# Preparing the keys of a cross-attention kernel: element-wise work one chunk later, maxima four chunks behind, weight loads in three groups

### What is the reference?

```python
def _L0_xattn_ref(Q, K, V, mask, Wq, bq, Wk, bk, Wv, bv, Wo, bo):
    q = _split_heads(Q @ Wq + bq)
    k = _split_heads(K @ Wk + bk)
    v = _split_heads(V @ Wv + bv)
    logits = jnp.einsum('bhqd,bhkd->bhqk', q, k) / jnp.sqrt(jnp.float32(DEPTH))
    logits = logits + mask * -1000000000.0
    attn = jax.nn.softmax(logits, axis=-1)
    ctx = jnp.einsum('bhqk,bhkd->bhqd', attn, v)
    ...
    return ctx @ Wo + bo

x = x + _L0_xattn_ref(_layernorm(x), ctx_1024, ctx_1024, mask, ...)
x = x + _L0_ffn_ref(_layernorm(x), ...)      # 31 experts, top 3, and a shared one
x = x + _L1_xattn_ref(_layernorm(x), ctx_1024, ...)
x = x + _L1_ffn_ref(_layernorm(x), ...)      # 32 experts, top 1, and a shared one
```

### What does the change do?

- In the preparation loop VectorE takes, in step s, `rest_of_keys` of chunk s-1 and `split_keys` of chunk s-2 (before: s+1 and s), and ScalarE casts chunk s-2 (before: s-1), ahead of the copy of a context chunk instead of behind it.
- `max_pair` and `maxima` run four chunks behind the keys (LAG) instead of two. The loop holds 9 steps of `max_pair` instead of 11, and the second loop 8 instead of 6, among which the 13 chunks of values are dealt out: two each in the first four steps and the last, one in the others. The softmax shift has place 10 instead of 8 in the order of PSUM use; it stays behind the same step of the maxima (m = 14).
- The eight loads of weights and biases have three semaphores: the keys' two first, the queries' two, the other four. Each reader waits for its own group.
- The first piece of the context is 4 tiles instead of 16 (pieces of 4, 12, 16 and 18 tiles).
- The mask's two transposes go into banks 5 and 6, ahead of the turn of the queries; the query matmuls into those banks wait until the mask has been split, and both halves of the queries are split ahead of any work on keys.

```diff
-SHIFT0 = 8
+SHIFT0 = 10
+LAG = 4
+CONTEXT_PIECES = [(0, 4), (4, 16), (16, 32), (32, FULL)]
...
             turn_ctx(0)
             turn_ctx(1)
-            pe.wait_ge(S["w_loaded"], 128)
+            pe.wait_ge(S["wk_loaded"], 32)
             keys(0)
             turn_ctx(2)
+            pe.wait_ge(S["mask_least"], 1)
+            pe.transpose(ps[:, 5, 0:P], small[:, 0:1].to_broadcast([P, P]), ident[:, :])
+            pe.transpose(ps[0:KT, 6, 0:P], maskp[:, :], ident[:, :]).then_inc(S["mask_turned"], 1)
             pe.wait_ge(S["xn_ready"], 1)
             turn(pe, xn, 3)
+            pe.wait_ge(S["wq_loaded"], 32)
+            pe.wait_ge(S["maskparts_ready"], 1)
             for half in range(2):
...
-            pe.wait_ge(S["mask_least"], 1)
-            pe.transpose(ps[:, 3, 0:P], small[:, 0:1].to_broadcast([P, P]), ident[:, :])
-            pe.transpose(ps[0:KT, 4, 0:P], maskp[:, :], ident[:, :]).then_inc(S["mask_turned"], 1)
             for c in range(1, STEPS):
                 keys(c)
                 if c + 2 < STEPS:
                     turn_ctx(c + 2)
-                if c == 2:
-                    pe.wait_ge(S["maskparts_ready"], 1)
+                if c == LAG:
                     pe.wait_ge(S["qparts_ready"], 2)
-                if c >= 2:
-                    max_pair(c - 2, 0)
-                    max_pair(c - 2, 1)
+                if c >= LAG:
+                    max_pair(c - LAG, 0)
+                    max_pair(c - LAG, 1)
...
-            for m in range(STEPS - 2, AHEAD):
+            pe.wait_ge(S["w_loaded"], 64)
+            c = 0
+            for m in range(STEPS - LAG, AHEAD):
                 max_pair(m, 0)
                 max_pair(m, 1)
-                c = 2 * (m - STEPS + 2)
-                values(c)
-                values(c + 1)
-                if c + 2 == SHIFT0:
+                for _ in range(2 if m < STEPS or m == AHEAD - 1 else 1):
+                    values(c)
+                    c += 1
+                if c == SHIFT0:
                     turn_shift(0)
-            values(STEPS - 1)
...
-            for s in range(1, STEPS + 1):
+            for s in range(1, STEPS + 2):
                 if s < STEPS:
                     copy_keys(s)
+                if s >= 2:
+                    cast_keys(s - 2)
                 if s + 2 < STEPS:
                     copy_context(s + 2)
-                cast_keys(s - 1)
...
-            dve.wait_ge(S["w_loaded"], 128)
-            rest_of_keys(0)
+            dve.wait_ge(S["wq_loaded"], 32)
             split_queries(0)
-            for s in range(STEPS):
-                if s + 1 < STEPS:
-                    rest_of_keys(s + 1)
-                split_keys(s)
-                if s == 0:
-                    split_queries(1)
+            split_queries(1)
+            for s in range(1, STEPS + 2):
+                if s <= STEPS:
+                    rest_of_keys(s - 1)
                 if s >= 2:
-                    maxima(s - 2, 0)
-                    maxima(s - 2, 1)
+                    split_keys(s - 2)
+                if s >= LAG:
+                    maxima(s - LAG, 0)
+                    maxima(s - LAG, 1)
...
-            for m in range(STEPS - 2, MAX_STEPS):
+            for m in range(STEPS + 2 - LAG, MAX_STEPS):
                 maxima(m, 0)
                 maxima(m, 1)
```

More of the change, by code:

```diff
@@ L234, in build_program @@
         names = """ident_done tail_zeroed mask_padded qones_ready slots_ready zeros_ready diag_ready diag_stored ones_ready values_ready sel_ready
-        x_loaded w_loaded mask_loaded mask_turned mask_least maskparts_ready mr_stored
+        x_loaded wk_loaded wq_loaded w_loaded mask_loaded mask_turned mask_least maskparts_ready mr_stored
         ffn_w_loaded chain var_ready std_ready xn_ready turn_ready turn_copied ctxT_ready ctxT_copied k_ready
@@ L283, in load_context @@
                 sp.dma_start(c_nat[:, a:b, :], context_rows[:, a:b, :]).then_inc(done, 16)
-            load_context(0, 16, ctx_loaded[0])
+            load_context(*CONTEXT_PIECES[0], ctx_loaded[0])
+            load_context(*CONTEXT_PIECES[1], ctx_loaded[1])
             sp.wait_ge(S["diag_stored"], 16)
@@ L292, in _ @@
               .then_inc(S["mask_loaded"], 16)
-            for i in range(1, 4):
-                load_context(16 * i, min(16 * i + 16, FULL), ctx_loaded[i])
+            for i in range(2, 4):
+                load_context(*CONTEXT_PIECES[i], ctx_loaded[i])
             sp.wait_ge(S["tail_zeroed"], 1)
@@ L360, in _ @@
                 if n == PASSES - 2:
-                    for i in range(4):
-                        load_context(16 * i, min(16 * i + 16, FULL), ctx_again)
+                    for a, b in CONTEXT_PIECES:
+                        load_context(a, b, ctx_again)
                     sp.dma_start(c_nat[0:KEY_TAIL, FULL, :], context_tail).then_inc(ctx_again, 16)
@@ L439, in _ @@
             pool.wait_ge(S["x_loaded"], 16)
-            pool.wait_ge(S["w_loaded"], 128)
+            pool.wait_ge(S["w_loaded"], 64)
             pool.tensor_tensor(res[:, :, :], x_nat[:, :, :],
@@ L544, in turn_ctx @@
                     pe.wait_ge(S["ctxT_copied"], s - 1)
-                if s % 4 == 0:
-                    pe.wait_ge(ctx_loaded[s // 4], 16 if s < 12 else 32)
+                for i, (a, b) in enumerate(CONTEXT_PIECES):
+                    if a == s * STEP_TILES:
+                        pe.wait_ge(ctx_loaded[i], 32 if b == FULL else 16)
                 if s == STEPS - 1:
@@ L941, in _ @@
         def _(act):
-            loads = [(w_q[:, :], wq), (cols[:, 0:1], col(bq)), (w_k[:, :], wk), (cols[:, 1:2], col(bk)), (w_v[:, :], wv),
-                     (w_o[:, :], wo), (bv_row[:, :], row(bv)), (bo_row[:, :], row(bo))]
-            for dst, src in loads:
+            act.dma_start(w_k[:, :], wk).then_inc(S["wk_loaded"], 16)
+            act.dma_start(cols[:, 1:2], col(bk)).then_inc(S["wk_loaded"], 16)
+            act.dma_start(w_q[:, :], wq).then_inc(S["wq_loaded"], 16)
+            act.dma_start(cols[:, 0:1], col(bq)).then_inc(S["wq_loaded"], 16)
+            for dst, src in [(w_v[:, :], wv), (w_o[:, :], wo), (bv_row[:, :], row(bv)), (bo_row[:, :], row(bo))]:
                 act.dma_start(dst, src).then_inc(S["w_loaded"], 16)
@@ L983, in _ @@
             copy_context(1)
-            act.wait_ge(S["w_loaded"], 128)
+            act.wait_ge(S["wk_loaded"], 32)
             copy_keys(0)
@@ L1193, in _ @@
             dve.wait_ge(S["mask_turned"], 1)
-            link(dve.tensor_reduce(small[:, 3:4], ps[:, 3, 0:P], AX.X, ALU.min))
+            link(dve.tensor_reduce(small[:, 3:4], ps[:, 5, 0:P], AX.X, ALU.min))
             link(dve.tensor_scalar(small[:, 1:2], small[:, 3:4], -1.0, None, ALU.mult))
             link(dve.tensor_scalar(small[:, 2:3], small[:, 1:2], -0.5, None, ALU.is_gt))
-            link(dve.tensor_scalar(mask_f, ps[0:KT, 4, 0:P], small[0:KT, 1:2], MASK_FILL, ALU.add, ALU.mult))
+            link(dve.tensor_scalar(mask_f, ps[0:KT, 6, 0:P], small[0:KT, 1:2], MASK_FILL, ALU.add, ALU.mult))
             split(mask_f, mask_r, mask_parts[:, 0, :], mask_parts[:, 1, :], mask_parts[:, 2, :])\
```

### What did one profiled run look like?

One profiled execution on the slowest core, in us unless ns is written; L12 is line 12 of the kernel. 1 busy time (PEld: TensorE's weight loads), 2 busy tenths in 40 slices (PEclk: granted clock), 3 DMA queues, 4 the chain that ended last, 5 costly groups with the idle time before them and its releaser, 6 DMA issues.

```text
span 1908.0 us, 29207 instructions
## 1 busy us (share of the span) xinstructions
PE 1743.7 (91%) x9718; PEld 723.8 (38%) x9718; DVE 1305.7 (68%) x1784; ACT 1150.8 (60%) x2312; POOL 96.7 (5%) x309
## 2 busy tenths in 40 slices
PE   3579999999999999999999999998699899998495
PEld 1242222222222222222222322222466577777353
DVE  3467888788888888888888888871466555554453
ACT  2237777777777777777777777778344466663131
POOL 1000000000000000000000000000000000000232
PEclk8669999999999999999999999999699899998698
DMA  3013202102012022021020120003011000000275
GB/s 99 13 26 35 22 3 24 16 10 22 11 16 22 3 23 22 2 24 18 8 22 12 14 22 4 3 1 124 17 36 39 6 1 0 0 0 1 89 230 155
DMA packets 55779, 57.08 MB, mean 30 GB/s; under 512 B 12505, under 2 KB 52009, under 8 KB 53801
## 3 DMA queue, kind: packets, MB, share of 16 engines
q1 hardware_dynamic: 47475, 46.85, 13.2%
q0 software_dynamic: 2432, 6.30, 1.1%
q10 hardware_dynamic: 5760, 2.49, 0.5%
HBM read 31.67 MB, written 6.44 MB: 20 GB/s over the span
## 4 chain that ended last, share of the span: by engine, by line
PE 83%; issue 5%; DVE 4%; ACT 4%; SPq 2%; DMA 1%; POOL 0%; ACTq 0%; POOLq 0%; DVEq 0%
PE ps L652 21%; PE ps L645 20%; PE ps L577 18%; PE ps L780 4%; PE ps L799 4%; PE ps L742 3%; PE ps L719 3%; PE ps L788 2%; ACT probs L1026 1%; PE ps L664 1%; PE ps L558 1%; DVE step_max L1229 1%; PE ps L589 1%; SPq L262 1%; DMA bo_row<-in_L_xattn_bo_dram 1%
## 5 line engine op out<-in xcount | busy, mean ns | idle before, releaser
L1229 DVE TENSOR_REDUCE step_max<-ps 128x2 f32<-128x1024 f32 (+1 forms) x832 | 963.4, 1200 | 224.0 <-PE ps L577 223.9
L1026 ACT ACTIVATE probs<-ps 128x512 f32<-128x512 f32 x1632 | 843.7, 604 | 300.1 <-PE ps L645 300.1
L577 PE MATMUL ps<-kbufs,qbufs 75*128 75x512 bf16 (+1 forms) x1664 | 499.2, 382 | 50.8 <-DVE step_max L1229 36.4
L645 PE MATMUL ps<-qbufs,kbufs 78*128 78x512 bf16 x1632 | 502.3, 383 | 7.3 <-ACT probs L1026 5.5
L652 PE MATMUL ps<-probs,v 128*9 128x512 f32 x3264 | 435.9, 596 | 0.0
L645 PEld LDWEIGHTS ps<-qbufs,kbufs 78*128 78x128 bf16 x1632 | 124.0, 96 | 543.7 <-ACT probs L1026 413.3
L577 PEld LDWEIGHTS ps<-kbufs,qbufs 75*128 75x128 bf16 x1664 | 161.9, 98 | 214.7 <-issue 57.1
L1365 DVE COPY probs<-ps 128x512 f32<-128x512 f32 (+1 forms) x104 | 69.7, 671 | 92.1 <-PE ps L788 92.1
L799 PE MATMUL ps<-kbufs,probs 128*128 128x128 f32 (+1 forms) x816 | 109.9, 278 | 0.1
L1079 ACT COPY k_parts<-ps 128x512 f32<-128x512 f32 (+1 forms) x104 | 59.1, 569 | 81.4 <-PE ps L780 80.6
L652 PEld LDWEIGHTS ps<-probs,v 128*9 128x9 f32 x3264 | 49.4, 88 | 154.9 <-ACT probs L1026 128.2
(11 more groups left out here) (217 smaller groups left out, 948.5 us busy)
## 6 DMA issues: line engine op xcount, KB each, us to landing
kbufs<-k_parts SPq DMA_DIRECT2D x45, 306.0 KB
kbufs<-in_ctx_dram SPq DMA_DIRECT2D x6, 1024.0 KB, 10.4
v<-L_ffn_routed_gate_w_dram SPq DMA_DIRECT2D x40, 128.0 KB, 3.0
v<-n_L_ffn_routed_up_w_dram SPq DMA_DIRECT2D x40, 128.0 KB, 3.7
v<-L_ffn_routed_down_w_dram POOLq DMA_DIRECT2D x40, 128.0 KB, 3.9
kbufs<-in_L_ffn_We_dram SPq DMA_DIRECT2D x62, 64.0 KB, 1.8
xs_sorted<-zeros SPq DMA_DIRECT2D x1, 2560.0 KB, 16.7
y_sorted<-kbufs SPq DMA_DIRECT2D x5, 512.0 KB, 4.6
```

What stands on the lines that cost most here:

```text
L577: last = pe.matmul(ps[:, 3 + t, 0:w], qbuf[n % 3][0:ROW_SHIFT, t * P:(t + 1) * P], kbuf[h % 3][0:ROW_SHIFT, s * BANK:s * BANK + w], start= ...
L645: pe.matmul(ps[:, place % RING_BANKS, :], kbuf[(n // 2) % 3][0:ROWS, t * P:(t + 1) * P], qbuf[n % 3][0:ROWS, :], start=True, stop=True).th ...
L1026: act.activation(probs[:, u % SLOTS, :], ps[:, place % RING_BANKS, :], ACT.Exp, scale=SCALE)\
L1229: dve.tensor_reduce(step_max[:, n % 2, 2 * pair:2 * pair + 2, s], ps[:, 3 + 2 * pair:5 + 2 * pair, 0:w], AX.X, ALU.max)\
```

### How long did it take before?

| | before |
|---|---|
| time, median of 3 runs | 1906.32 us (1906.27 to 1907.12) |
| the profiled execution: its own time, span | 1909.6 us, 1908.0 us |
| busy: TensorE, VectorE, ScalarE | 91%, 68%, 60% of the span |
| chain of waits: TensorE, VectorE, ScalarE | 83%, 4%, 4% of the span |
| granted TensorE clock, mean | 0.945 |

### Faster or slower?

Run time went down by 2.4%.

The changed kernel takes 1860.36 us (median of 4 runs, 1858.83 to 1861.22) against 1906.3 us: a ratio of 0.9757, 95% interval 0.974 to 0.9774, so 45.9 us less. The profiled execution after took 1861.22 us, its span is 1859.6 us.

The account below looks back on a forecast made before the run. The prediction took one ring through three engines to bound a preparation chunk, no engine being full. 43 us saved in the loop, 2 to 3 lost behind it and 1 or 2 gained at the start made 42 off: 1864 us, between 1856 and 1874.

Parts of the forecast that it names:

- a ring through three engines: Preparation loop: maxima, matmuls, copy, subtractions and cast wait on one another; putting the element-wise work off breaks this, 43 us saved.
- 4.3 us a chunk: Preparation loop after the change: a chunk lasts as long as its fullest engine, VectorE 3.7 us, with some hand-over.
- the forecast of 38.7: Preparation loop: nine steps make 38.7 us instead of eleven in 81.7, 43 us saved.
- The second loop: Loop behind the preparation loop: eight steps of maxima instead of six, 21 to 22 us against 19.3, 2 to 3 lost.
- The start: Ahead of the preparation loop: early loads end a wait until 16.44 us, partly offset by the new order, 1 or 2 us gained.
- The way to a slower kernel: Preparation loop: a chunk's three key DMAs come late and hold every step at 9.5 us, giving about 1914 us.
- the 42 forecast: Whole kernel: the sum of the forecast's terms, 42 us off, with the passes unchanged.
- the first loop's term: Preparation loop: 43 us saved, from nine steps in 38.7 us instead of eleven in 81.7.
- the 1864: Whole kernel: the expected time in us, between 1856 and 1874.

### Why was the prediction right?

**The main cause: a ring through three engines was broken by giving each hand-over a chunk of time.** Before, a chunk of the preparation took 8.1 us in its steady part, though VectorE had only 3.7 us of work in it: maxima, max matmuls, key matmul, copy out of PSUM, subtraction, cast, subtraction and the next maxima stood one behind the other, and one subtraction alone waited 43.0 us in nine chunks for ScalarE's copy. One chunk on the chain of waits of the kernel before:

```profile
57.00 1.04 PE ps L577 x2
58.04 1.72 PE ps L558 x2
59.78 0.69 ACT probs L972
...
61.52 0.53 ACT k_parts L979
62.07 0.69 DVE k_parts L1220
62.76 1.15 DVE step_max L1229
...
65.09 1.03 PE ps L577 x2
```

From one pair of max matmuls (L577) to the same pair of the next chunk are 65.09 - 57.00 = 8.09 us, through the key matmul (L558), ScalarE's copy (L972) and cast (L979), VectorE's second subtraction (L1220) and its maxima (L1229). The forecast named the first subtraction between copy and cast; here ScalarE's copy of a context chunk, 0.59 us from 60.94 on, stands on the chain in its place, and the change took the cast out from behind that copy too. After the change the subtraction's wait is 0.0, VectorE is busy in 20.86 of 20.86 us, and a chunk takes 3.48 us. Of the 48.4 us between the two profiled spans, 49.8 come from this loop, 1.9 from the start, 3.7 go back in the loop behind it; the 32 passes of the attention and all behind them take 1766.95 us before and 1766.55 after. By the profiles, 16.1 of the 49.8 come already when the maxima alone are moved four chunks behind (nine steps in 65.6 us instead of eleven in 81.7), and the other 33.7 when the element-wise work is put off as well (the nine steps in 31.9 us). The forecast put the gain there and named this cause.

**Both halves of the change are needed, and they do different things.** With the maxima four chunks behind but the element-wise work in its old order, a chunk still took 8.09 us, and the kernel 1896.23 us against 1907.82: 11.6 us less, with two of the eleven slow steps moved to the second loop. With the element-wise work put off but the maxima only two chunks behind, a chunk took 9.87 us and the kernel 1935.11 us against 1909.47, since TensorE's max matmuls then needed the very keys that VectorE had just split, and these had first to go through DMAs: 3.74 us from the split's end to the max matmuls, with the next key matmul, copy, cast and split behind them. The distance of the maxima does not shorten a chunk by itself; it takes two steps out of the loop and makes room for that transfer, which the other half needs. Whether three chunks would be enough was not run.

The Trainium skill's page DMA: Bandwidth & Descriptors, section Anatomy of one DMA, gives a DMA a fixed cost of about 2.0 us whatever its size, described for the GpSimd path. Here the transfers were issued by SyncE, and one of 24 KB took 2.19 us on the chain; the number fits, though the path is another.

**The clock is a part of it, and a consequence.** TensorE's granted clock in the loop was 0.59 before and 0.87 after (0.92 in the six steady chunks, 0.50 in the last 4 us), with no matmul added and less idle time between them; with the maxima alone moved it stayed at 0.55. With the kernel before kept at a clock of 1.00 by matmuls of zeros in the idle time, a chunk took 6.81 us and the kernel 1895.89 us against 1907.82. So the clock alone gives about 12 us (7 to 16 by the interval); at a full clock the ring is still nearly twice as long as VectorE's work. What the higher clock is worth once the ring is broken was not run: 11.6 us for the distance alone and 11.9 for the clock alone do not add up to the 45.9 of the whole.

**What was mis-sized.** The forecast took 4.3 us a chunk: VectorE's 3.7 and a hand-over of 0.6, which was a guess that no row gave. It measured 3.48 in the steady part, 3.55 over the nine steps. No hand-over was left here, with every input a chunk old. And the busy time of before, 3.7 us, was too long as a price: with each instruction right behind the last, a subtraction is still listed with 0.68 us, but the next instruction starts 0.60 us after it (50.11, 50.71, 51.31 us on the timeline). Nine steps at 0.75 us less are the 6.8 us by which the loop beat the forecast of 38.7. The Trainium skill's page VectorE: DVE Perf Modes, section The DRAIN you can't avoid, says that the next operation does not start until the pipe of the one before has emptied, and adds that one which is not held starts earlier; the 0.60 us between starts of instructions listed with 0.68 agree with the second.

**The second loop** was forecast at 21 to 22 us instead of 19.3, with every step bound by two reductions at 2.4 us, and took 23.0. Its first four steps, with two chunks of values each, go by TensorE instead: 13.4 us from 70.01 on, 3.41 of them for the first two chunks of values, at a granted clock of 0.53 (70 to 76 us), where the next two take 1.79. The kernel before had the same 3.41 us; new against it are the two more steps of maxima. Only then does the chain of waits stand on VectorE, six reductions in a row, 6.89 us from 83.92 on. The loss is 3.7 us, a little over the 2 to 3 of the forecast.

**The start** gained 1.9 us, within the forecast of 1 to 2. With all weight loads on one semaphore again the first max matmul came at 41.88 us instead of 38.08, so the groups alone are worth 3.8 us. The forecast put the loss that eats part of it on the queries going ahead of the keys and on the mask's rows behind the first keys in the DMA queue. But with the element-wise work alone in its old order, and queries and mask as in the changed kernel, that matmul came at 35.84 us, 2.2 us sooner: 1.2 of them are lost by the work put off, since ScalarE now copies the next chunk between the first subtraction and its cast, and 0.9 in one longer cast of the queries, whose cause is open. The size was right, the reason only in part.

**The way to a slower kernel**, key DMAs that come late and hold every step at 9.5 us, did not come with the maxima four chunks behind: VectorE waited 0.0 us over six chunks. With two chunks it did, at 9.87 us a chunk. The 1914 us given for it are some 3 too many by the forecast's own terms: nine steps at 9.5 make 85.5, 3.8 more than 81.7, and with 2 to 3 lost behind the loop and 1 to 2 gained ahead of it that is about 1911.

The larger gain in the loop and the larger loss behind it make 48 us in the profiles against the 42 forecast; the medians differ by 45.9. That the profiled execution of before was 3.3 us slower than its median accounts for most of the gap between these last two numbers, but where in the kernel that execution lost it is open. Within the forecast's sum the first loop's term is 6.8 us off and the second loop's about 1.2 the other way; that the two cancel in part, and leave the time within 4 us of the 1864, is luck.

### What carries over to other kernels?

Where no engine is full and the chain of waits goes round through several of them in one step, let each engine work on data one step old, and see what then stands between producer and reader: if that is a DMA, give its issue and landing steps of their own; without them this change made the kernel slower, 1935 us against 1909. Where every input is a step old, price the new step by the fullest engine with nothing added, and by the times between starts rather than the listed durations. Work that is moved out of a loop to make room must be counted where it goes.

### What did the runs show of the hardware?

- TensorE's granted clock rose with no matmul added to the loop: 43.4 us of matmuls in 80 us before (42 to 122 us) went with 0.59, 13.97 in 20.86 after with 0.92. It fell to 0.50, its lower level, in the last 4 us of the loop, where TensorE had no more key matmuls, and was 1.00 from 76 to 94 us, among the matmuls of the values. Matmuls of zeros whose result nothing reads raised it as well: 15.90 us busy in 20 went with 1.00. The key matmul then takes 0.88 us on the chain instead of 1.72.
- VectorE's subtractions of 128x512, listed with 0.68 us, start 0.60 us apart when nothing holds them.
